# Five channel norms of a fused two-layer image model: variance by one dense matmul per quad, 1/sqrt as exp(-0.5 ln) on ScalarE

### Which function is being tuned?

```python
def _rmsnorm(x, g):
    n = jnp.sqrt(jnp.sum(x * x, axis=1, keepdims=True))
    return x / jnp.maximum(n, 1e-12) * g[None, :, None, None] * 8.0
def _ln_c(v, eps=1e-06):                      # _ln_t: the same over the last axis, eps 1e-5
    m = jnp.mean(v, axis=1, keepdims=True)
    s = jnp.var(v, axis=1, keepdims=True)
    return (v - m) / jnp.sqrt(s + eps)

x = x + conv0(_ln_c(x))    # norm 0; conv0: rmsnorm, linear attention, rmsnorm ("rms")
t = t + ffn0(_ln_t(t))     # norm 1; 8 experts, batch norms sqrt(v + 1e-3) inside
x = x + conv1(_ln_c(x))    # norm 2; offsets by a 3x3 convolution, bilinear samples, 3x3 weights
t = t + ffn1(_ln_t(t))     # norm 3; 8 experts, top 2, gelu
```

### What was edited?

The variance keeps the channels on the partitions: one 128x128x512 matmul of the squares with a block of 1/64 gives every channel row the variance of its pixel, so nothing is turned back. ScalarE takes Ln (with eps as bias) and Exp with scale -0.5 of the whole quad, into `sq`, and VectorE multiplies with the centred values straight from PSUM, without the copy and the reciprocal. The quads no longer meet at one small tile. The batch norms' 1/sqrt of expert layer 0 is made in the same way. Nine `load_table` calls become five, `keep_clock` goes from the norms, and two matmuls on zeros stand at the start (WARM = 2).

```diff
+            def variance(n, q, slot, b):
                 pe.wait_ge(a_sq, QUADS * n + q + 1)
-                return by_pixel_rows(bank(7), w("mean"), range(4 * slot, 4 * slot + 4))
+                mm(bank(b), w("mean"), sq[:, slot, :], start=True, stop=True).then_inc(p_var, 1)
...
+            pe.wait_ge(v_still, 1)
+            for _ in range(WARM):
+                mm(bank(7), still[:, 0:P], still[:, :], start=True, stop=True)
...
             pe.wait_ge(s_w[2], 16)
-            layer_norm(1, residual, logits0).then_inc(p_f, 1)
+            pe.wait_ge(v_xa, 1)
+            centred(2, 0)
+            square_sums(QUADS - 1)
+            pe.wait_ge(v_xa, 2)
+            centred(3, 1)
+            variance(1, 0, 0, 6)
...
                 if q > 0 and c == 1:
                     variance_of(q - 1)
-                if q > 0 and c == 2:
-                    deviation_of(q - 1)
...
-            layer_norm(3, lambda q: pe.wait_ge(v_xd, 4 if q == 0 else PAIRS + 2), logits1).then_inc(p_g, 1)
+            for q in range(QUADS + 3):
+                if q < QUADS:
+                    pe.wait_ge(v_xd, 4 if q == 0 else PAIRS + 2)
+                    centred(q, q)
+                if 0 < q <= QUADS:
+                    if q > 2:
+                        pe.wait_ge(a_ln, 3 * QUADS + q - 2)
+                    variance(3, q - 1, q - 1, 5 + q % 2)
+                if q >= 3:
+                    pe.wait_ge(v_xn, 3 * QUADS + q - 2)
+                    last = logits1(q - 3)
+            last.then_inc(p_g, 1)
...
+            def log_of(n, q, slot, b, e):
+                act.wait_ge(p_var, QUADS * n + q + 1)
+                fn(sq[:, slot, :], bank(b), ACT.Ln, bias=e).then_inc(a_ln, 1)
+
+            def inverse_root(n, q, slot):
+                act.wait_ge(a_ln, QUADS * n + q + 1)
+                fn(sq[:, slot, :], sq[:, slot, :], ACT.Exp, scale=-0.5).then_inc(a_rs, 1)
...
+            inverse_norm(0)
+            inverse_norm(1)
+            for q in range(QUADS + 1):
+                if q < QUADS:
+                    squares(1, 2 + q, q, q)
+                if q < QUADS - 2:
+                    inverse_norm(q + 2)
+                if q > 0:
+                    log_of(1, q - 1, q - 1, 6 + (q - 1) % 2, eps[:, 1:2])
+                    inverse_root(1, q - 1, q - 1)
...
+            def scaled(n, q, slot, b, target):
+                dve.wait_ge(a_rs, QUADS * n + q + 1)
+                view = (lambda v: v) if n != 2 else (lambda v: v.rearrange(IMAGES, p=2, h=HH))
+                tt(target(q), view(bank(b)), view(sq[:, slot, :]), ALU.mult).then_inc(v_xn, 1)
...
+            for q in range(3):
+                floored(q)
             for q in range(QUADS):
-                dve.wait_ge(p_zb, q + 1)
-                rms.link(stt(quad(Z, q), quad(Z, q), g28[:, :], bank(7 - q), ALU.mult, ALU.mult))
-                tt(quad(X, q), quad(X, q), quad(Z, q), ALU.add).then_inc(v_xa, 1)
-            normalise(1)
+                rescaled(q)
+                if q == 0:
+                    floored(QUADS - 1)
+                if q > 0:
+                    scaled(1, q - 1, q - 1, 1 + q, lambda q: quad(XN, q))
+            scaled(1, QUADS - 1, QUADS - 1, 1 + QUADS, lambda q: quad(XN, q))
```

More of the change, by code:

```diff
@@ L48 @@
 ROW_BANKS = (2, 7)
+WARM = 2
 GATE_BANKS = (7, 5, 4, 6)
@@ L131, in metaformer @@
         sq = sb("sq", [P, QUADS, QN])
-        rs = sb("rs", [P, NT * 2])
         eps = sb("eps", [P, 3])
+        still = sb("still", [P, QN])
         warm = sb("warm", [P, 16])
@@ L225, in metaformer @@
         PS = ctx.enter_context(nc.psum_tensor("PS", [P, 8, 512], F32))
-        def ln_tiny(n):
-            return (0, 1, 2, 2 + QUADS)[n]
         def bank(b):
@@ L239, in metaformer @@
             ("v_eps", "v_g1", "v_const", "v_id", "a_bn", "v_bn", "v_bnc", "p_sc", "v_w2"))
-        p_cen, a_sq, v_xc, p_var, v_u, a_rt, v_rs, p_bc, v_xn, v_ln = (sem(n) for n in
-            ("p_cen", "a_sq", "v_xc", "p_var", "v_u", "a_rt", "v_rs", "p_bc", "v_xn", "v_ln"))
+        p_cen, a_sq, p_var, v_u, a_ln, a_rs, v_xn, v_still = (sem(n) for n in
+            ("p_cen", "a_sq", "p_var", "v_u", "a_ln", "a_rs", "v_xn", "v_still"))
         g_wh, g_wp = (sem(n) for n in ("g_wh", "g_wp"))
@@ L249, in metaformer @@
             ("p_ekTm", "p_ctx", "v_ctx", "p_G", "v_G", "p_y", "a_z", "v_ata", "v_atb", "v_rk"))
-        a_zsq, p_ss, v_ru, a_rrt, v_rrs, p_zb, v_xa, v_rms = (sem(n) for n in
-            ("a_zsq", "p_ss", "v_ru", "a_rrt", "v_rrs", "p_zb", "v_xa", "v_rms"))
+        a_zsq, p_ss, v_ru, a_rln, a_rr, v_xa, v_rms = (sem(n) for n in
+            ("a_zsq", "p_ss", "v_ru", "a_rln", "a_rr", "v_xa", "v_rms"))
         v_f, v_fc, v_lg, a_lg, p_f, a_gr = (sem(n) for n in ("v_f", "v_fc", "v_lg", "a_lg", "p_f", "a_gr"))
@@ L379, in keep_clock @@
                     mm(bank(b)[:, 0:P], w("ident"), w("ident"), start=True, stop=True)
[L381 to L395, removed]
@@ L397, in centred @@
             def centred(b, q):
                 mm(bank(b), w("centre"), quad(X, q), start=True, stop=True).then_inc(p_cen, 1)
-            def variance(n, q, slot):
+            def variance(n, q, slot, b):
                 pe.wait_ge(a_sq, QUADS * n + q + 1)
-                return by_pixel_rows(bank(7), w("mean"), range(4 * slot, 4 * slot + 4))
-            def layer_norm(n, ready, logits=None):
-                for q in range(QUADS):
-                    ready(q)
-                    centred(q, q)
[L410 to L422, removed]
@@ L424, in _ @@
-            pe.wait_ge(s_w[0], 16)
-            layer_norm(0, lambda q: pe.wait_ge(s_x[q], 16))
+                mm(bank(b), w("mean"), sq[:, slot, :], start=True, stop=True).then_inc(p_var, 1)
+            pe.wait_ge(v_still, 1)
+            for _ in range(WARM):
+                mm(bank(7), still[:, 0:P], still[:, :], start=True, stop=True)
+            pe.wait_ge(s_w[0], 16)
+            for q in range(QUADS + 1):
+                if q < QUADS:
+                    pe.wait_ge(s_x[q], 16)
+                    centred(q, q)
+                if q > 0:
+                    variance(0, q - 1, q - 1, 3 + q)
@@ L526, in _, with square_sums @@
                     output(p, u)
[L528 to L532, removed]
+            def square_sums(q):
+                pe.wait_ge(a_zsq, 2 * q + 2)
+                if q >= 2:
+                    pe.wait_ge(v_ru, q - 1)
+                mm(bank(q % 2), w("blockones"), sq[:, q, :], start=True, stop=True).then_inc(p_ss, 1)
             context(PAIRS - 2, 0)
@@ L536, in _ @@
             turn_round(PAIRS - 1, 1)
-            square_sums(range(0, 3))
+            square_sums(0)
             output(PAIRS - 2, 0)
             context(PAIRS - 1, 1)
-            square_sums(range(3, PAIRS - 2))
+            square_sums(1)
             context_out(PAIRS - 1, 1)
-            square_sums(range(PAIRS - 2, PAIRS - 1))
+            square_sums(2)
             output(PAIRS - 1, 1)
[L546 to L560, removed]
             def logits0(q):
@@ L565, in logits0 @@
                     for j in range(HALF):
-                        last = mm(bank(4 + j)[:, 0:E0], XN[:, p * NPX + j * P:p * NPX + (j + 1) * P], w("wr"),
+                        last = mm(bank(2 + j)[:, 0:E0], XN[:, p * NPX + j * P:p * NPX + (j + 1) * P], w("wr"),
                                   start=(p == 0), stop=(p == PAIRS - 1))
@@ L570, in _ @@
             pe.wait_ge(s_w[2], 16)
-            layer_norm(1, residual, logits0).then_inc(p_f, 1)
+            pe.wait_ge(v_xa, 1)
[4 more added lines that the diff above has]
+            variance(1, 0, 0, 6)
+            pe.wait_ge(v_xa, 3)
+            centred(4, 2)
+            variance(1, 1, 1, 7)
+            pe.wait_ge(v_xa, 4)
+            centred(5, 3)
+            pe.wait_ge(a_ln, QUADS + 1)
+            variance(1, 2, 2, 6)
+            pe.wait_ge(a_ln, QUADS + 2)
+            variance(1, 3, 3, 7)
+            for q in range(QUADS):
+                pe.wait_ge(v_xn, QUADS + max(q + 1, 2))
+                last = logits0(q)
+            last.then_inc(p_f, 1)
             def gates0(step):
@@ L603, in variance_of @@
             def variance_of(r):
[L604 to L608, removed]
+                variance(2, r, 0, 7)
             def up0(m):
@@ L740, in _ @@
             offsets(1, 1)
-            pe.wait_ge(a_rt, ln_tiny(2) + QUADS)
+            pe.wait_ge(a_ln, 3 * QUADS)
             to_pixel_rows(1, 1)
-            deviation_of(QUADS - 1, 5)
             offsets(2, 0)
@@ L912, in squares @@
                 fn(sq[:, slot, :], bank(b), ACT.Square).then_inc(a_sq, 1)
[L914 to L923, removed]
-            act.wait_ge(v_eps, 3)
-            load_table(ACT.Sqrt)
-            layer_norm(0, None)
-            act.wait_ge(s_w[2], 16)
-            fn(sc1[:, :], w("bv1"), ACT.Sqrt, bias=eps[:, 2:3]).then_inc(a_bn, 1)
-            fn(sc2[:, :], w("bv2"), ACT.Sqrt, bias=eps[:, 2:3]).then_inc(a_bn, 1)
-            load_table(ACT.Exp)
+            def log_of(n, q, slot, b, e):
```

(93 more changed lines are left out.)

### What does the profiler show before the change?

One profiled execution on the slowest core, in us unless ns is written; L12 is line 12 of the kernel. 1 busy time (PEld: TensorE's weight loads), 2 busy tenths in 40 slices (PEclk: granted clock), 3 DMA queues, 4 the chain that ended last, 5 costly groups with the idle time before them and its releaser, 6 DMA issues.

```text
span 535.6 us, 9317 instructions
## 1 busy us (share of the span) xinstructions
PE 488.7 (91%) x3498; PEld 255.2 (48%) x3498; DVE 303.7 (57%) x525; ACT 277.4 (52%) x537; POOL 22.9 (4%) x41
## 2 busy tenths in 40 slices
PE   6588989998999987857999999999998999999996
PEld 4455657784444455643444444444672333333331
DVE  2767771533755665873777778778454433333333
ACT  2345461115434336995444444444327677767764
POOL 2100100000010000220000000000000000000000
PEclk9899996787999997996999999999989999999999
DMA  8100000000000000000000000000000000000000
GB/s 322 67 1 1 1 0 0 1 1 1 0 3 1 1 1 0 1 1 1 0 2 1 1 1 1 1 1 2 0 1 2 0 20 2 0 21 0 21 0 21
DMA packets 3074, 6.74 MB, mean 13 GB/s; under 512 B 224, under 2 KB 2400, under 8 KB 2912
## 3 DMA queue, kind: packets, MB, share of 16 engines
q1 hardware_dynamic: 3040, 6.24, 3.2%
HBM read 5.20 MB, written 1.05 MB: 12 GB/s over the span
## 4 chain that ended last, share of the span: by engine, by line
PE 72%; DVE 12%; ACT 10%; issue 5%; DMA 1%; DVEq 0%; ACTq 0%; SPq 0%
PE PS L845 11%; PE PS L807 11%; PE PS L859 10%; PE PS L698 4%; PE PS L393 4%; DVE sq L1432 4%; PE PS L384 3%; PE PS L398 3%; PE PS L618 3%; PE PS L664 3%; PE PS L630 3%; PE PS L785 2%; PE PS L647 2%; PE PS L486 2%; ACT arena L1037 2%
## 5 line engine op out<-in xcount | busy, mean ns | idle before, releaser
L1432 DVE TENSOR_TENSOR sq<-PS,Z 128x512 f32<-128x512 f32 x144 | 92.7, 686 | 38.2 <-PE PS L795 37.2
L1115 ACT ACTIVATE arena<-PS,W 128x512 f32<-128x512 f32 x128 | 77.6, 688 | 41.6 <-PE PS L845 41.4
L807 PE MATMUL PS<-sq,IK 128*64 128x256 f32 x576 | 80.8, 402 | 5.6 <-DVE sq L1432 5.4
L845 PE MATMUL PS<-XN,W 64*128 64x512 f32 x256 | 65.6, 629 | 1.5 <-ACT arena L1115 1.5
L1500 DVE SCALAR_TENSOR_TENSOR arena<-PS,W,arena 128x512 f32<-128x512 f32 x32 | 24.0, 751 | 73.7 <-PE PS L859 70.9
L859 PE MATMUL PS<-arena,W 128*64 128x512 f32 x256 | 62.2, 605 | 0.0
L1043 ACT ACTIVATE IK<-PS 128x320 f32<-128x320 f32 x64 | 25.9, 412 | 61.8 <-PE PS L698 61.7
L807 PEld LDWEIGHTS PS<-sq,IK 128*64 128x64 f32 x576 | 36.5, 140 | 33.3 <-DVE sq L1432 17.2
L1081 ACT ACTIVATE Z<-PS 128x512 f32<-128x512 f32 x72 | 42.9, 595 | 12.4 <-DVE sq L1432 9.0
L845 PEld LDWEIGHTS PS<-XN,W 64*128 64x128 f32 x256 | 22.4, 190 | 42.7 <-ACT arena L1115 27.2
L698 PE MATMUL PS<-wdp,XC 128*128 128x256 f32 (+1 forms) x128 | 33.9, 352 | 1.1 <-ACT IK L1043 1.1
(11 more groups left out here) (170 smaller groups left out, 663.9 us busy)
## 6 DMA issues: line engine op xcount, KB each, us to landing
W<-pack SPq DMA_DIRECT2D x1, 1568.0 KB, 12.1
X<-x SPq DMA_DIRECT2D x4, 256.0 KB, 3.6
out<-X SPq DMA_DIRECT2D x4, 256.0 KB, 2.1
W<-pack SPq DMA_DIRECT2D x1, 776.0 KB, 8.8
W<-pack SPq DMA_DIRECT2D x1, 742.0 KB, 7.4
W<-pack SPq DMA_DIRECT2D x1, 419.5 KB, 6.1
s<-sel SPq DMA_DIRECT2D x1, 352.0 KB, 12.5
W<-pack SPq DMA_DIRECT2D x1, 192.0 KB, 2.4
```

What stands on the lines that cost most here:

```text
L807: last = mm(PS[i * C:(i + 1) * C, 7, u * NPX:(u + 1) * NPX], IK[:, u, i, h, k * C:(k + 1) * C], M[:, s, i, h, :], start=(k == 0 and h == 0 ...
L845: mm(bank(UP_BANKS[2 * c + i]), w("mw1")[own, at:at + P], quad(XN[own, :], q), start=True, stop=True)\
L1115: fn(H[:, n % 8, :], bank(UP_BANKS[2 * c + i]), ACT.Gelu, bias=w("mb1")[:, 2 * e + c:2 * e + c + 1])\
L1432: tt(M[:, s, i, :, :], bank(2 + 2 * s + i).rearrange("r (h n) -> r h n", h=HALF), bc(hx[:, s, i, :], 1, HALF), ALU.mult).then_inc(v_M, 1)
```

### What were the times without the change?

| | |
|---|---|
| median of 3 runs | 541.69 us (538.47 to 542.94) |
| profiled execution, its span | 537.39 us, 535.6 us |
| busy share PE, DVE, ACT, POOL | 91%, 57%, 52%, 4% |
| chain that ended last, by engine | PE 72%, DVE 12%, ACT 10%, issue 5% |
| granted clock 88 to 96 us, 116 to 120 us, 396 to 400 us | 0.50, 0.53, 0.57 |
| granted clock 134 to 190 us | 1.00 |
| loads of ScalarE's tables before a `warm` activation | 9, of 1283 ns |

### Faster or slower?

The edit cost 6.3% of the run time.

The changed kernel takes 570.88 us (median of 10 runs, 568.82 to 574.28), the kernel before 538.71 us (10 runs): a ratio of 1.063, 95% interval 1.059 to 1.067. It is 32 us slower, where 531 us had been forecast. The profiled execution has a span of 566.9 us against 535.6 us. The ratios, and they alone, leave out slower runs of the kernel before, those over 541 us: three of the ten here, two of the 13 beside the first three experiments and three of the 7 beside the last two.

What follows compares the result with a forecast made beforehand. TensorE (91% busy) was taken to bound the kernel, with the last-ending chain running through it at every norm. The terms -6 - 3 - 3 + 2 - 1 = -11 us gave 531 us, range 524 to 538 us.

Steps and rivals of the forecast that it cites:

- The sign: Whole kernel: chances of 0.80 faster by over 1%, 0.12 within 1% and 0.08 slower.
- the strongest way to the other side: Ln and Exp share no loaded table: twenty quads pay two 1.28 us loads each, 51 us more, about 582 us.
- Norm 0: First norm: eight dense matmuls, then the last quad's passes, end it near 15.3 us instead of 18.5, 3 us less.
- Norm 3: Norm ahead of the last experts: quads overlap and the experts start after about 11.5 us, 6 us less.
- Norm 2 with the experts: Norm 2: four dense matmuls cost 3.6 us against 8.5 of short ones; 3 us less, despite two more long ScalarE passes.
- a table load: The table load in the first experts goes, 1 us less.
- Rms with norm 1: Last square to the experts: four quads nearly one after another, 27 us against 25, 2 us more.
- the order: Rms with norm 1: VectorE holds the third quad's rescaling behind the first quad's product; part of the 27 us.
- the half clock: Rms with norm 1 reckoned at half clock, within 27 us; elsewhere, TensorE's idle stretches might eat some microseconds of the gain.

Runs made afterwards that it cites:

- the first three experiments: Changed kernel with one hand-loaded table for Ln and Exp, 528.98 us; that kernel with useless loads in rms and norm 1, 542.88 us, or in norm 2, 535.77 us.
- the last two: One-table kernel with VectorE's four rescalings ahead of norm 1's products, 518.66 us; one-table kernel with 40 empty matmuls in TensorE's gaps, 522.85 us.

### Why was the prediction wrong?

**The sign was wrong for one reason: Ln and Exp did not share a loaded table.** The forecast was 531 us, 524 to 538; 570.9 us were measured, against 538.7 before. The forecast had named this very case as the strongest way to the other side, 51 us of loads and 582 us in all, but gave slower only 0.08. In the trace 40 loads of 1.28 us stand ahead of Ln and Exp passes, 38 in the norms and 2 at the batch norms; with the others they are 46 against 10 before. With nothing altered but the loads, placed by hand so that one set serves both functions, the kernel took 529.0 us, a ratio of 0.986 (0.978 to 0.994) to the kernel before. So the loads cost 42 us, more than the whole 32 us lost. By stages of the two profiled executions the difference is 9.2 us in norm 0, 13.9 in rms with norm 1, 6.0 in the experts with norm 2 and 9.8 in the samples with norm 3; the remaining 2.3 us, in the attention and the last experts, are within the spread of one and the same program. The step that failed was to weigh the change as if the two functions shared what is loaded; the profile before had no Ln at all, its 1/sqrt being Sqrt and a reciprocal, so nothing in it showed Ln beside Exp.

The Trainium skill, "ScalarE: Activation LUTs", section "Table sets: the hidden batching unit", says of Ln followed by Exp that one load serves both, as one set holds both. The trace with automatic loads does not agree: 38 of the 40 Ln and Exp passes of the norms have a load of 1.28 us of their own. The run with hand-placed loads does agree: six loads in all, and none between an Ln and an Exp. The Trainium skill, "ScalarE: Activation LUTs", section "What ACT_TABLE_LOAD costs", puts a switch of sets at about 2.66 us with its drain. Here it takes 1.3 us: a load starts 0.02 us after the Ln ahead of it ends, and the Exp 0.02 us after the load. An estimate by that figure of the Trainium skill would be 106 us for 40 loads; the measurement decides.

**The price named for that case, 51 us, counted every load in full.** It took two loads for each of twenty quads and added them to a sum of 531. Forty loads came, but 42 us of loss. With useless loads of the joint set put back into the one-table kernel, 16 in rms and norm 1 (20.5 us of loads) cost 13.9 us, 12.8 of them in that stage, and 8 in norm 2 (10.3 us of loads) cost 6.8 us, 5.9 of them in that stage. A load was hidden where its pass had to wait anyway: ahead of Ln, which without the load waited 1.5 us for the variance matmul in three quads of norm 2 and 0.4 to 1.1 us in three quads of norm 1, and ahead of rms's second and third quad, whose rescaling was held up by VectorE's queue. The load ahead of Exp had next to nothing to hide under in norms 1 and 2. In norm 2 it put off the experts' passes that follow in ScalarE's queue, and each quad's round over the experts grew by 1.27 us, from 14.38 to 15.65.

**Norm 0, forecast 3 us less: right once the loads are gone, or a little too much.** It ended at 18.5 us before, at 24.9 us after the change and at 15.7 us with one table; in four other kernels with this same norm 0 it ended at 16.1 to 17.0 us.

**Norm 3, forecast 6 us less by overlapping the quads: right once the loads are gone.** From the first centring to the last experts' first matmul were 17.7 us before, 21.0 after the change and 11.3 with one table.

**Norm 2 with the experts, forecast 3 us less for fewer short matmuls and 1 us for a table load: right in sum once the loads are gone.** From the experts' first matmul to the bilinear samples 125.0 us became 121.0 with one table, and 127.0 as the change stood. A full round over the experts went from 15.3 to 14.4 us, and the stretch of the first experts, where the table load had been, from 29.1 to 28.5.

**Rms with norm 1, 2 us more: right in mechanism, too small.** The forecast added up 27 us for 25.1, since VectorE holds each rescaling behind the product of the quad two before it, and TensorE runs at half clock. With one table it took 32.3 us, so 7 us more; this term of the sum was mis-sized. The last two rescalings came 7.3 and 7.0 us after the one before: for the last one these are rescaling and addition of one quad 1.5 us, its centring 2.1 and square 0.6, another 0.7 until the variance of the quad before it is there, that quad's Ln and Exp 1.4 and its product 0.6. With all rescalings ahead of the products the stage took 20.8 us, and the kernel 518.7 us; with the order kept and empty matmuls in TensorE's gaps 25.3 us, at a granted clock of 0.99 instead of 0.68. The forecast had named both the order and the half clock, but gave no time for any link of the chain, so which link it took too short stays open. The kernel before had been granted 0.84 in this stage, not half clock throughout.

The parts add up: norm 0 2.8 us less, norm 3 6.4, the experts with norm 2 4.0, rms with norm 1 7.2 more, make 6.0 us less. The one-table span is 9.9 us shorter; of the other 3.9 us, 2.3 are in the attention, into which the change puts three dense square sums and which took 70.6 to 74.7 us in five programs that are the same there, and 1.6 are in the sampling, which the change does not touch. So it is partly luck that 529.0 us with one table lies so near the 531 forecast: the terms of the forecast gave 6 us less and not 11, and stages that it left out gave the rest.

### What carries over to other kernels?

Before a pair of ScalarE functions is put on each tile, look in a trace or the compiled program for how many table loads stand between them. If the automatic placement alternates, load a set that holds both by hand, or do all of one function first. A load takes longer than the pass it serves here (1.28 against 0.63 us), and on a chain of one quad after another more than half of its time counted (12.8 of 20.5 us, and 5.9 of 10.3 us beside the experts).

Where a stage runs quad by quad through three engines, put the producer of the next quad ahead of the consumer of the last one in an engine's queue: that edit alone shortened its stage by 11.5 us here, some of it through the clock.

### What did the runs show of the hardware?

- A table load of the set that is already active takes as long as any other, 1283 ns in the trace; 16 of them in rms and norm 1 made the kernel 13.9 us longer.
- TensorE's clock fell where it lost its short matmuls and came back when the gaps were filled. Rms and norm 1 were granted 0.84 when TensorE was busy all of the time (25.1 of 25.1 us, with short matmuls), and 0.68 when it had gaps (20.0 of 32.3 us, with dense ones). A centring, an f32 matmul of 128x128x512 in two passes, took 2.08 us there instead of 1.02 to 1.13, and the levels are 1.2 and 2.4 GHz. With 40 empty 128x128x128 matmuls in the gaps the granted clock was 0.99 and the stage took 25.3 us. The Trainium skill, "TensorE: Matmul & The Clock Gate", section "Part 1: The HAM clock gate (the 'warmup' mystery)", ties the clock to how busy TensorE has lately been, and between these runs the trace agrees. The busy time of the profile does not tell it all, though: from 88 to 96 us the kernel before was granted 0.50 with TensorE busy in all 8.0 us.
- Norm 2, which ran beside the experts' matmuls, was no free place for extra ScalarE work: TensorE was 98% busy there in the kernel before (54.6 of 56.0 us from 134 to 190 us), but with the loads TensorE waited 1.20 us in each round for the experts' own passes, which stood behind Exp in ScalarE's queue.
